# Adds on GpSimd, a copy on VectorE and a new order of ScalarE's queue in a wavelet and convolution kernel

**Trace summary.** How to read it: one execution, slowest core, us unless ns; L and a number is a source line. 1 busy time by engine, 2 the same in 40 slices (tenths; PEclk the granted TensorE clock), 3 DMA queues, 4 the chain that set the end, 5 groups by cost and what they waited for, 6 DMA issues and landing times.

```text
span 1958.9 us, 131540 instructions
## 1 busy us (share of the span) xinstructions
PE 1763.1 (90%) x53696; PEld 1330.7 (68%) x53696; DVE 1373.8 (70%) x2804; ACT 1391.2 (71%) x2341; POOL 583.6 (30%) x1054
## 2 busy tenths in 40 slices
PE   6778888888888868999999999999999999999993
PEld 6778888888888866566666666666666666666661
DVE  2668888888888832677776777777777677677775
ACT  3668888888888836667677667767767767777671
POOL 0000000000000000445544544544544554454455
PEclk8899999999999968999999999999999999999996
DMA  5898888888888847899999999999999999999974
GB/s 185 195 239 262 264 268 262 260 264 262 268 262 262 260 118 177 262 292 293 288 286 295 289 286 289 297 285 290 289 294 281 296 289 284 287 293 289 295 226 121
DMA packets 285566, 514.44 MB, mean 263 GB/s; under 512 B 36568, under 2 KB 200792, under 8 KB 285528
## 3 DMA queue, kind: packets, MB, share of 16 engines
q1 hardware_dynamic: 235320, 377.40, 64.7%
q0 software_dynamic: 50208, 136.52, 21.3%
HBM read 343.11 MB, written 170.66 MB: 262 GB/s over the span
## 4 chain that ended last, share of the span: by engine, by line
PE 35%; DMA 23%; issue 20%; DVE 14%; ACT 3%; POOL 2%; POOLq 1%; DVEq 1%; SPq 0%; ACTq 0%
DMA out_dram<-z 20%; PE banks L512 14%; PE banks L523 6%; PE banks L641 4%; PE banks L662 3%; PE banks L687 3%; DVE z L1062 3%; DVE z L1008 3%; PE banks L672 3%; DVE z L912 2%; DMA y<-in_x_dram 2%; PE banks L705 2%; DVE resid L919 2%; POOL out_dram L462 2%; ACT x_rows L749 2%
## 5 line engine op out<-in xcount | busy, mean ns | idle before, releaser
L462 POOL DMA_DIRECT2D out_dram<-z x1038 | 577.4, 557 | 634.2 <-DVE z L1008 345.5
L512 PE MATMUL banks<-bands,y 64*64 64x70 f32 x16384 | 524.9, 224 | 98.5 <-ACT x_rows L749 44.7
L512 PEld LDWEIGHTS banks<-bands,y 64*64 64x64 f32 x16384 | 490.5, 135 | 124.7 <-issue 118.3
L523 PE MATMUL banks<-sums,x_rows 64*64 64x70 f32 x16384 | 529.5, 224 | 4.3 <-issue 4.3
L1062 DVE TENSOR_TENSOR z<-banks,y 128x512 f32<-128x512 f32 x520 | 357.4, 687 | 244.5 <-ACT y L846 107.3
L523 PEld LDWEIGHTS banks<-sums,x_rows 64*64 64x64 f32 x16384 | 488.1, 135 | 7.0 <-issue 6.9
L846 ACT ACTIVATE y<-banks,b_scaled,lnw_col 128x512 f32<-128x512 f32 x520 | 409.8, 788 | 0.0
L836 ACT COPY q_sb<-banks 128x384 f32<-128x384 f32 x260 | 124.6, 479 | 354.6 <-PE banks L641 354.6
L672 PEld LDWEIGHTS banks<-up_w,q_sb 64*64 64x64 f32 x10400 | 267.9, 133 | 144.6 <-issue 144.6
L842 ACT ACTIVATE y_sq<-banks,b_cent 128x512 f32<-128x512 f32 x520 | 361.3, 695 | 1.4 <-PE banks L672 0.6
L641 PE MATMUL banks<-w_rows,m_rows 128*64 128x128 f32 x5200 | 343.5, 279 | 13.7 <-DVE w_rows L1001 13.7
(11 more groups left out here) (39 smaller groups left out, 1242.8 us busy)
## 6 DMA issues: line engine op xcount, KB each, us to landing
x_rows<-in_x_dram SPq DMA_DIRECT2D x526, 256.0 KB, 5.9
out_dram<-z POOLq DMA_DIRECT2D x1038, 128.0 KB, 5.6
y<-in_x_dram SPq DMA_DIRECT2D x256, 512.0 KB, 4.6
m_rows<-m_scratch SPq DMA_DIRECT2D x260, 259.0 KB, 4.5
m_scratch<-m_out SPq DMA_DIRECT2D x128, 259.0 KB, 4.2
sums<-in_bands_dram SPq DMA_DIRECT2D x1, 536.0 KB, 9.0
x_rows<-in_spread_dram SPq DMA_DIRECT2D x1, 512.0 KB
m_scratch<-m_out POOLq DMA_DIRECT2D x12, 32.4 KB, 4.1
```

The source lines that it names most:

```text
L462: pool.dma_start(out[b, :, bass.ds(low + g, 1), :].rearrange("c h w -> c (h w)"), z[g * C:(g + 1) * C, u if r >= 0 else 1 - u, t, :]).then ...
L512: last = nc.tensor.matmul(h_bank(q)[HB * c:HB * c + HB, :, HB * k + at:HB * k + at + n], x_in[rows, s, k, P * q + HB * c:P * q + HB * c + HB],
L523: last = nc.tensor.matmul(w_bank(v)[HB * c:HB * c + HB, :, HB * (k // 2) + at:HB * (k // 2) + at + QW], hfilt[rows, s % 2, q, 1 - f, P * b ...
```

**Old kernel.**

- median of 3 executions: 1953.88 us (1953.27 to 1964.02)
- the profiled execution's own time: 1960.61 us
- its span: 1958.9 us
- mean granted TensorE clock: 0.97
- TensorE busy: 1763.1 us (90%)
- VectorE busy: 1373.8 us (70%)
- ScalarE busy: 1391.2 us (71%)
- GpSimd busy (DMA issue): 583.6 us (30%)
- HBM read and written: 343.11 MB and 170.66 MB, 262 GB/s over the span

**Task.**

```python
aW, dW = _dwt_last(x)                 # along W, 512 -> 259
_, u_LH = _dwt_axis(aW, -2)           # along H
u_HL, _ = _dwt_axis(dW, -2)
gm = jnp.sqrt(u_LH ** 2 + u_HL ** 2 + 1e-08)
g = 1.0 / (1.0 + gm ** 2 / _K ** 2)
up = lambda t: jax.image.resize(t, (B, C, H, W), method='linear')
u_k = x + up(g * u_LH) + up(g * u_HL)
y = jnp.einsum('bchw,oc->bohw', u_k, conv_w) + conv_b[None, :, None, None]
t = jnp.moveaxis(y, 1, -1)
mu = jnp.mean(t, axis=-1, keepdims=True)
var = jnp.mean((t - mu) ** 2, axis=-1, keepdims=True)
t = (t - mu) / jnp.sqrt(var + _LN_EPS) * ln_w + ln_b
return jnp.moveaxis(jax.nn.relu(t), -1, 1)
```

**Patch.**

- LAGS goes from 12 to 10.
- The sum of the squares of S and D moves from VectorE to GpSimd.
- The copy of the first pair of S and D banks moves from ScalarE to VectorE.
- On ScalarE, ln comes after both H copies of a step, not between them.
- The tail's rows are loaded in eight DMAs, one in each of eight trips of the loop, in place of six DMAs ahead of the loop. The order of the tail's work on ScalarE and VectorE follows the rest.
- In the output stage the first estimate of 1/sigma comes one tile sooner on ScalarE; VectorE's read of the variance moves from the beginning of its tile 2 to the end of tile 1, and the Newton step's last product to the end of tile 3.
- The last 14 ReLUs are done on ScalarE in place of VectorE.

The hunk left out declares the semaphore `sq_seen`.

```diff
--- before.py
+++ after.py
@@ -36,7 +36,7 @@
 TP = TROWS * TIMG
 TGROUP = 64
 NTAIL = NIMG // TGROUP
-LAGS = 12
+LAGS = 10
 K_GATE = 0.1
 LN_EPS = 1e-5
 GATE_ONE = 1.0 + 1e-8 / K_GATE ** 2
...
@@ -349,9 +350,10 @@
                 sp.dma_start(m_dram[:, 0, :], zero_row[:]).then_inc(pads_out, 16)
                 sp.dma_start(m_dram[:, MPAD - 1, :], zero_row[:]).then_inc(pads_out, 16)
 
-            def load_tail(r):
-
-                sp.dma_start(x_last[r * TIMG:(r + 1) * TIMG], x_tail[:, :, H - TROWS + r, :]).then_inc(tail_in, 16)
+            def load_tail(g):
+
+                sp.dma_start(x_last[:, bass.ds(g, 1), :], x_tail[:, bass.ds(g, 1), H - TROWS:, :].rearrange(
+                    "i g r w -> r i (g w)")).then_inc(tail_in, 16)
 
             def store_m(i, u):
 
@@ -378,9 +380,11 @@
                 if i == 2 * XB + 1:
                     sp.wait_ge(ready, WREADY)
                     sp.dma_start(tail_band[:], c_bands[0:TP, nb + ns:]).then_inc(tail_in, 16)
-                if i > 2 * XB + 1:
-                    load_tail(i - 2 * XB - 2)
-            with sp.Fori(4, NIMG // XB) as p:
+            with sp.Fori(4, 4 + NIMG // TIMG) as p:
+                for k in range(XB):
+                    image(p, k)
+                load_tail(p - 4)
+            with sp.Fori(4 + NIMG // TIMG, NIMG // XB) as p:
                 for k in range(XB):
                     image(p, k)
 
@@ -441,6 +445,23 @@
 
         @block.gpsimd
         def _(pool):
+            def energies(i4, s):
+
+                i = XB * i4 + s
+                pool.wait_ge(sq_done, i + 1)
+                if not (isinstance(i, int) and i == 0):
+                    pool.wait_ge(resid_done, i)
+                pool.sem_inc(sq_seen, 1)
+                parts = sq.rearrange("p k h s n -> p (k h) s n")
+                nc.gpsimd.tensor_tensor(energy, parts[:, :, 0], parts[:, :, 1], ALU.add).then_inc(energy_done, 1)
+
+            for s in range(XB):
+                energies(0, s)
+            with pool.Fori(1, NIMG // XB) as p:
+                for s in range(XB):
+                    energies(p, s)
+            for i in range(NTAIL):
+                energies(NIMG // XB, i)
             for i in range(NTAIL):
                 pool.wait_ge(m_done, 2 * (NIMG + i + 1))
                 for blk in range(2):
@@ -617,7 +638,7 @@
                                                 start=(k == 0), stop=(k == 3), skip_group_check=True)
                     last.then_inc(w_done, 1)
 
-            pe.wait_ge(tail_in, 16 * (TROWS + 1))
+            pe.wait_ge(tail_in, 16 * (NIMG // TIMG + 1))
             for i in range(NTAIL):
                 h_tail(i)
             for i in range(NTAIL):
@@ -749,14 +770,14 @@
                 nc.scalar.copy(hfilt[:, s % 2, q].rearrange("p f n -> p (f n)")[:, 0:n], banks[:, q, 0:n]
                                ).then_inc(h_copied[q], 1)
 
-            def copy_sd(i4, s, blk):
+            def copy_sd(i4, s):
 
                 i = XB * i4 + s
-                act.wait_ge(w_done, 4 * i + 2 * blk + 2)
-                if blk == 0 and not (isinstance(i, int) and i < XB):
+                act.wait_ge(w_done, 4 * i + 4)
+                if not (isinstance(i, int) and i < XB):
                     act.wait_ge(scaled_done, i - XB + 1)
-                nc.scalar.copy(sd[:, s, blk].rearrange("p h s n -> p h (s n)"),
-                               banks[:, 4 + 2 * blk:6 + 2 * blk, 0:2 * HALF]).then_inc(sd_done[blk], 1)
+                nc.scalar.copy(sd[:, s, 1].rearrange("p h s n -> p h (s n)"),
+                               banks[:, 6:8, 0:2 * HALF]).then_inc(sd_done[1], 1)
 
             def squares(i4, s):
 
@@ -791,18 +812,16 @@
                 one, two = (not (isinstance(i4, int) and XB * i4 + s < n) for n in (1, 2))
                 ahead = ago(i4 + 1, s, XB - 1)
                 if one:
-                    copy_sd(*ago(i4, s, 1), 1)
+                    copy_sd(*ago(i4, s, 1))
                 if two:
                     squares(*ago(i4, s, 2))
                 if after:
                     copy_h(*ahead, 1)
-                if two:
-                    log(*ago(i4, s, 2))
                 if after:
                     copy_h(*ahead, 3)
                 if two:
+                    log(*ago(i4, s, 2))
                     exp(*ago(i4, s, 2))
-                copy_sd(i4, s, 0)
 
             last = NIMG // XB - 1
             for q in (1, 3):
@@ -814,17 +833,16 @@
                     step(p, s)
             for s in range(XB):
                 step(last, s, after=s < XB - 1)
-            copy_sd(last, XB - 1, 1)
+            copy_sd(last, XB - 1)
             for i in range(NTAIL):
                 for q in (1, 3):
                     copy_h(last + 1, i, q, TGROUP // TIMG * TP)
-            for s in range(XB - 2, XB):
-                squares(last, s)
-                log(last, s)
-                exp(last, s)
             for i in range(NTAIL):
-                for blk in range(2):
-                    copy_sd(last + 1, i, blk)
+                squares(last, XB - 2 + i)
+                copy_sd(last + 1, i)
+                log(last, XB - 2 + i)
+                exp(last, XB - 2 + i)
+            for i in range(NTAIL):
                 squares(last + 1, i)
                 log(last + 1, i)
                 exp(last + 1, i)
@@ -863,8 +881,8 @@
                             square_y(p, t)
                         elif not first:
                             square_y(p - 1, 2 * TPS + t)
-                    if k % TPS == 2 and not (first and k == 2):
-                        first_rsqrt(2 * p + k // TPS - 1, 1 - k // TPS, first)
+                        if t % TPS == 0 and not (first and t == 0):
+                            first_rsqrt(2 * p + t // TPS - 1, 1 - t // TPS, first)
                     if not (last and k == tiles - 2):
                         copy_q(p, k + 2)
 
@@ -878,6 +896,10 @@
             square_y(TRIPS, TPS - 2)
             square_y(TRIPS, TPS - 1)
             first_rsqrt(STEPS - 1, 0, False)
+            for k in range(TPS - LAG, TPS):
+                act.wait_ge(norm_done, 2 * TPS * TRIPS + k + 1)
+                nc.scalar.activation(z_tile(k), z_tile(k), ACT.Relu, bias=lnb_col[:]
+                                     ).then_inc(relu_done[k % TPS // RG], 16)
 
 
         @block.vector
@@ -902,20 +924,19 @@
                 nc.vector.tensor_tensor(sd[:, s, :, 1, :, 0:HALF - P], sd[:, s, :, 0, :, P:HALF],
                                         sd[:, s, :, 1, :, 0:HALF - P], ALU.add).then_inc(folded, 1)
 
-            def energies(i4, s):
+            def copy_sd(i4, s):
 
                 i = XB * i4 + s
-                dve.wait_ge(sq_done, i + 1)
-                if not (isinstance(i, int) and i == 0):
-                    dve.wait_ge(resid_done, i)
-                parts = sq.rearrange("p k h s n -> p (k h) s n")
-                nc.vector.tensor_tensor(energy, parts[:, :, 0], parts[:, :, 1], ALU.add).then_inc(energy_done, 1)
+                dve.wait_ge(w_done, 4 * i + 2)
+                nc.vector.tensor_copy(sd[:, s, 0].rearrange("p h s n -> p h (s n)"),
+                                      banks[:, 4:6, 0:2 * HALF]).then_inc(sd_done[0], 1)
 
             def gate(i4, s, part):
 
                 i, u = XB * i4 + s, s % 2
                 if part == 0:
                     dve.wait_ge(rec_done, i + 1)
+                    dve.wait_ge(energy_done, i + 1)
                     nc.vector.scalar_tensor_tensor(resid[:], energy, GATE_ONE, rec[:, u],
                                                    ALU.add, ALU.mult).then_inc(resid_done, 1)
                 if part == 1:
@@ -945,13 +966,12 @@
                     copy_h(*ahead, 0)
                 if three:
                     gate(*ago(i4, s, 3), 0)
-                if two:
-                    energies(*ago(i4, s, 2))
                 if after:
                     copy_h(*ahead, 2)
                 if three:
                     gate(*ago(i4, s, 3), 1)
                     gate(*ago(i4, s, 3), 2)
+                copy_sd(i4, s)
                 if one:
                     fold(*ago(i4, s, 1))
 
@@ -984,12 +1004,11 @@
             for part in range(3):
                 gate(last, 1, part)
             for s in range(XB - 2, XB):
-                energies(last, s)
+                copy_sd(last + 1, s - XB + 2)
                 for part in range(3):
                     gate(last, s, part)
             for i in range(NTAIL):
                 fold(last + 1, i)
-                energies(last + 1, i)
                 for part in range(3):
                     gate(last + 1, i, part)
 
@@ -1070,26 +1089,25 @@
                     if k % 2 == 0 and not (last and k == tiles - 2):
                         copy_q(p, k + 2)
                     if stats and at == 2:
-                        read_variance(n, 1 - u, first)
+                        newton(n, 0)
+                        newton(n, 1)
                     if stats and at == 4:
```

(14 more changed lines are left out.)

**Estimate beforehand.** It took late H copies in a full ScalarE queue to hold the wavelet stage, and the variance wait to be TensorE's only large output-stage wait. Gains of 15, 21 and 4 us summed to 40 us: 1914 us, range 1872 to 1962.

**Outcome.** Change in run time: -3.7%.

| | before | after |
|---|---|---|
| median | 1954.61 us (4 runs, 1953.27 to 1964.02) | 1886.0 us (4 runs, 1878.72 to 1888.76) |
| ratio | | 0.9633, 95% interval 0.9591 to 0.9675 |
| profiled execution, its own time | 1960.61 us | 1878.72 us |
| its span | 1958.9 us | 1877.0 us |
| TensorE, VectorE, ScalarE, GpSimd busy | 1763.1, 1373.8, 1391.2, 583.6 us | 1751.0, 1469.2, 1358.0, 739.1 us |

A forecast was written before the change was run, and what follows sets the result against it.

The forecast's parts named there:

- The late H copies are a matter of order in a full ScalarE queue: Wavelet stage: TensorE idles 0.57 us an image ahead of its row matmuls; ScalarE's share is 4.28 us an image.
- VectorE gives up a 0.705 us add and takes the copy, so it stays near 4.1 us: Wavelet stage: VectorE's load per image, 4.08 us before, was to stay near 4.1 us after trading add for copy.
- the strongest way to a slower kernel that I named: Wavelet stage: GpSimd's add excludes VectorE work, 5.49 us an image, 63 us more there, 1992 us; most of 0.13 chance.
- 0.12 us an image, 15 us over 128: Wavelet stage: the part of TensorE's 0.57 us idle time per image counted as coming back.
- The bound behind it: Wavelet stage: recovering all 0.57 us means 4.43 us an image and 297 GB/s, above the output stage's 290.
- TensorE's wait for VectorE's read of the variance: Output stage: 28.3 of 800 us, or 42 us over some 1,190 us; half counted, 21 us, with DMA engines 94% busy.
- ScalarE and VectorE reach it about one tile sooner: Output stage: both engines were to reach the variance wait about one tile sooner, within the term counted at 21 us.
- The last ReLUs: End of the output stage: fourteen ReLUs of 0.485 us leave VectorE, partly hidden under stores, 4 us.

**Why the prediction was right in direction and too small.**

I forecast 1914 us, 40 us less, and it was 1886 us, 69 us less. The main cause of the gain is the order of the work, not the work taken off ScalarE. Four changes of order are worth 98 us together: ln behind both H copies on ScalarE, ten pieces between the halves of the array in place of twelve, the tail's rows loaded in eight spread DMAs, and the new places in the output stage's queues. The two moves between engines, the add to GpSimd and the copy to VectorE, take 25 to 30 us back. With ln behind both H copies as the only change the kernel took 1920.2 us, 35 us less; with the output stage's reordering alone 1918.6 us, 36 us less; with the new loads of the tail's rows alone 1942.6 us, 13 us less. Everything but the two moves took 1856.2 us, 98 us less than before, and the whole change 1886.0 us.

- "The late H copies are a matter of order in a full ScalarE queue" was right. Before, ScalarE stood 0.70 us of every image ahead of ln, for an add of VectorE, with an H copy behind it. ScalarE's 4.28 us of work and this wait make 4.98 of the 5.00 us. I read the shares and did not add up this wait; its release by the swap alone brought 5.00 down to 4.65 us. On the kernel with both moves made, putting ln back between the copies cost 63 us and took the wavelet stage to 5.38 us an image: without the swap, the moves would have been a loss there.

- The step that failed is "VectorE gives up a 0.705 us add and takes the copy, so it stays near 4.1 us". VectorE's busy time went from 326 to 391 us in 400, 4.08 to 4.69 us an image (391.27/83.4). The copy costs what the add did (0.697 for 0.705 us), but the gate's second product grew from 695 to 1515 ns, as it meets GpSimd's add and ends 0.57 us behind it, in one image where the add had begun 0.35 us before it and, with the pieces twelve apart, in one where it had begun 0.59 us before it. (The product grew by 0.82 us and the busy time by 0.61. In the trace an instruction that follows another without a pause starts some 0.08 us before the other's end, and after the change VectorE has about two pauses fewer an image.) This was the mechanism of the strongest way to a slower kernel that I named, an add of 1.41 us with no VectorE work beside it, 1992 us. Its size was 0.82 us an image and not 1.41: the add takes 1.30 us, and a PSUM copy covers its beginning. It did not turn the result, since the new place of ln had given more. The Trainium skill, page "SBUF — State Buffer", section "Who interferes with whom", says that a VectorE instruction with two SBUF inputs contends with a GpSimd one that reads SBUF, and that one with at most one, outside VectorE's 2-port modes, does not; the traces agree, 1515 ns for the product and 686 ns for the PSUM copy beside the add. The Trainium skill, page "GPSIMD Engine Reference", section "4.1 Engine selection", calls a two-input elementwise operation on GpSimd about twice as slow; the trace has 1297 ns against 705, 1.84 times.

- Of the two moves, the add gave nothing: with it back on VectorE and all else as in the changed kernel, the kernel took 1881.6 us, the same as 1886.0 within the intervals. With the copy back on ScalarE as well it took 1856.2 us, so the copy on VectorE costs some 25 us, measured with the adds on VectorE; the add on GpSimd with the copy left on ScalarE was not run. VectorE was the engine with the long gate chain, and the work went to it from one that had in part only been waiting.

- "0.12 us an image, 15 us over 128" was the sized term of the wavelet stage; the trace shows 0.20 us, 25 us. It is a balance of gains and a loss, and so luck has a part in its being near. The bound behind it, that at 4.43 us an image the stage would need 297 GB/s where the output stage had 290, was not what held the changed kernel: it ran at 4.80 us and 275 GB/s, with VectorE busy 4.69 us of each image. With both moves undone the stage ran at 4.53 us an image and 291 GB/s, with TensorE idle 15 of 400 us ahead of its row matmuls, 5.9 of them for image loads.

- The distance of ten pieces had no term in my sum. On the changed kernel, going back to twelve cost 20 us (4.80 to 4.96 us an image); by the waits this goes through a ring between TensorE and VectorE's copies.

- The tail's loads had no term either, and were 13 us. Before, six loads of 256 KB onto 16 partitions each went out between 76 and 111 us, the DMA engines were full at 216 GB/s (231 to 248 in three other kernels with these loads), image loads took 8.4 us to land in place of 4.6, and TensorE waited 18.6 us for them and not 6.2.

- TensorE's wait for VectorE's read of the variance was put at 42 us, of which I counted half for the DMA engines at 94%. (From the end of the transition to the end of the span it is 1,219 us and not 1,190, which makes 43.) It gave 35 us in the output stage. The discount was wrong: the share went to 98% and the rate from 290 to 297 GB/s, with TensorE idle 7 of 800 us. "ScalarE and VectorE reach it about one tile sooner" named two causes where one worked: with VectorE's order alone the stage took the same 1143.8 us as with both.

- The last ReLUs, put at 4 us, came to some 3 us at the end of the span: 44.2 us with them on VectorE and 41.0 with them on ScalarE, in two kernels with the same output stage but for them and ScalarE's sooner estimate.

The terms as measured are 25 us for the wavelet stage's images, 13 for the tail's loads, 35 for the variance and 3 for the ReLUs, 76 in all where the medians have 69, as they come from different executions. My 40 us lacked the tail's loads and the piece distance, halved the variance without need, and had no price for the stretched product. What stays open is what the piece distance gives with the copy on ScalarE. From ln's new place alone at 4.65 us to everything but the moves at 4.53 us is 0.12 us an image or 15 us, and the distance is the only other difference that lasts through the stage, but it was not run by itself.

**What to carry to other kernels.**

Add an engine's idle time per turn to its busy time before deciding that it has too much work: where they make up the whole turn, first ask what stands behind the instruction that waits, and let ready work that another engine needs go ahead of it. Before work moves to GpSimd, look at what VectorE does in the same microsecond; if the add's start is tied by a semaphore to VectorE's own queue, the two meet in every turn. Loads that look small in bytes (1.5 MB here, worth 13 us) can still take DMA time from the stream beside them, so look at the time to landing of the other transfers.

**What the runs showed of the hardware.**

- A VectorE product of two SBUF operands (128x524, float32) that starts inside a GpSimd add of two SBUF operands took 1.51 and 1.28 us in the two images shown (mean 1515 and 1394 ns), not 0.695, and ended 0.57 us behind the add whether it began 0.35 or 0.59 us into it. VectorE's copies out of PSUM kept their 686 ns. GpSimd's add took 1297 ns (1282 to 1448 over the run).
- The DMA engines ran at a share of 0.98 and 297 GB/s in the output stage with TensorE idle under 1% of the time; a share of 0.94 was no limit.
- With six loads of 256 KB onto 16 partitions each within 35 us the rate in 80 to 120 us was 216 GB/s at a share of 1.10 (231 to 248 at 1.05 to 1.07 in three other kernels); with eight loads of 192 KB onto 96 partitions, one in four images, it was 260 and 265 GB/s at 0.81 and 0.85 in two kernels. In the packets of the traces the 2 KB rows of these loads took a median of 237 ns in the kernel before (158 to 241 ns in three others with the first form) and 84 ns in the second form. Whether the partitions or the pace does it was not tried.
